# Gated cross-attention with a LoRA expert layer: the beginning reordered, the last product and the store in two halves

**Trace summary.** The page is one execution under the profiler, slowest core; times in us unless marked ns, Lnnn a source line. Parts: engine busy times, 40 slices in busy tenths (PEclk is TensorE's granted clock), DMA queues, the critical chain, the costliest instruction groups (busy, mean ns, idle before and its releaser), DMA issues.

```text
span 390.6 us, 7328 instructions; the slowest of 8 cores (386.0 to 390.6 us)
## 1 busy us (share of the span) xinstructions
PE 376.3 (96%) x2091; PEld 323.2 (83%) x2091; DVE 287.1 (74%) x433; ACT 230.3 (59%) x389; POOL 264.8 (68%) x203
## 2 busy tenths in 40 slices
PE   6899899999999999999999999999999999999986
PEld 6899599878988999877988989987988989868672
DVE  0685869886888449876888449876898369989952
ACT  2366538863974427863975428863884438859510
POOL 0103816996599827997589727998589719998901
PEclk9699999999999999999999999999999999999999
DMA  7953031012300050013310051012410030070000
GB/s 177 318 194 111 27 107 29 14 44 107 129 7 3 0 215 29 4 52 108 110 28 2 0 210 34 3 54 74 143 29 0 3 107 2 15 284 3 1 2 27
DMA packets 6919, 27.38 MB, mean 70 GB/s; under 512 B 1120, under 2 KB 1632, under 8 KB 4704
## 3 DMA queue, kind: packets, MB, share of 16 engines
q1 hardware_dynamic: 6880, 26.92, 20.6%
HBM read 26.65 MB, written 0.26 MB: 69 GB/s over the span
## 4 chain that ended last, share of the span: by engine, by line
PE 89%; DVE 4%; issue 3%; ACT 2%; DMA 2%; DVEq 0%; ACTq 0%; SPq 0%
PE psum L1177 28%; PE psum L1179 27%; PE psum L1178 27%; PE psum L1226 5%; DVE running_max L813 2%; DMA ctx_raw<-in_ctxT 2%; ACT scoresT L509 1%; PE psum L1505 1%; PE psum L1500 0%; ACT ctx_hi L470 0%; DVE acc L874 0%; PE psum L1513 0%; DVE f_out L1169 0%; DVE row_sum L847 0%; DVE v_lo L801 0%
## 5 line engine op out<-in xcount | busy, mean ns | idle before, releaser
L391 POOL TENSOR_TENSOR pT_lo<-scoresT,pT_hi 128x512 fp32r<-128x512 f32 (+1 forms) x104 | 132.8, 1299 | 54.4 <-ACT pT_hi L548 54.1
L509 ACT ACTIVATE scoresT<-psum 128x512 f32<-128x512 f32 (+1 forms) x104 | 60.2, 594 | 29.8 <-PE psum L1179 24.8
L813 DVE TENSOR_TENSOR running_max<-psum,running_max 128x512 f32<-128x512 f32 (+1 forms) x88 | 60.6, 689 | 15.8 <-ACT scoresT L509 11.0
L532 ACT ACTIVATE scoresT<-scoresT 128x1024 f32<-128x1024 f32 (+1 forms) x64 | 56.2, 893 | 25.4 <-DVE scoresT L825 24.7
L548 ACT ACTIVATE pT_hi<-scoresT 128x512 fp32r<-128x512 f32 (+1 forms) x104 | 63.5, 627 | 7.9 <-PE psum L1179 5.3
L825 DVE TENSOR_TENSOR scoresT<-scoresT,psum 128x1024 f32<-128x1024 f32 (+1 forms) x64 | 62.4, 1013 | 6.7 <-PE psum L1226 6.7
L841 DVE TENSOR_TENSOR psum<-psum,scoresT 128x512 f32<-128x512 f32 x88 | 61.2, 695 | 5.1
L1177 PE MATMUL psum<-wv_hi,ctx_lo 128*128 128x256 f32 (+1 forms) x208 | 59.0, 284 | 0.0
L1179 PE MATMUL psum<-wv_hi,ctx_hi 128*128 128x256 f32 (+1 forms) x208 | 58.5, 281 | 0.0
L1178 PE MATMUL psum<-wv_lo,ctx_hi 128*128 128x256 f32 (+1 forms) x208 | 58.3, 280 | 0.0
L1177 PE MATMUL psum<-ctx_hi,wk_lo 128*128 128x384 f32 (+1 forms) x128 | 47.0, 367 | 3.8 <-DVE ctx_lo L773 3.8
(11 more groups left out here) (142 smaller groups left out, 703.5 us busy)
## 6 DMA issues: line engine op xcount, KB each, us to landing
wq_raw<-in_Wq SPq DMA_DIRECT2D x8, 1024.0 KB, 4.9
wo_raw<-in_Wo SPq DMA_DIRECT2D x7, 1024.0 KB, 4.9
ctx_raw<-in_ctxT SPq DMA_DIRECT2D x6, 384.0 KB, 9.4
wk_raw<-in_Wk SPq DMA_DIRECT2D x8, 256.0 KB, 2.7
wv_raw<-in_Wv SPq DMA_DIRECT2D x4, 512.0 KB, 3.7
last_wo_raw<-in_Wo SPq DMA_DIRECT2D x1, 1024.0 KB, 5.8
WbT<-in_WbT SPq DMA_DIRECT2D x1, 1024.0 KB, 8.3
ctx_raw<-in_ctxT SPq DMA_DIRECT2D x2, 449.0 KB, 14.2
```

The lines of the kernel that those rows point to most:

```text
L391: pool.tensor_tensor(lo[0:n, :], sT[0:n, kt, :], f32(hi[0:n, :]), ALU.subtract)\
L509: act.activation(sT[0:n, kt, :], bank(kt % S_RING)[0:n, :], ACT.Copy).then_inc(s_ev, 1)
L532: act.activation(part, part, ACT.Exp).then_inc(ex_s, 1)
L813: dve.tensor_tensor(rmax[0:n, :], bank(kt % S_RING)[0:n, :], so_far, ALU.max).then_inc(mx_s, 1)
```

**Timings so far.**

| | before |
|---|---|
| median time, us (3 runs, 389.74 to 391.17) | 390.92 |
| time of the profiled execution, us | 392.17 |
| span of its slowest core (core 1), us | 390.6 |
| spans of all cores, us | 386.0 to 390.6 |
| busy share of TensorE / VectorE / GpSimd / ScalarE | 96 / 74 / 68 / 59% |
| core 1, 8 to 12 us: TensorE busy, granted clock | 1.04 us, 0.82 |
| core 1, 12 to 18 us: TensorE busy, granted clock | 6.00 us, 0.55 |
| core 1, 100 to 140 us: TensorE busy, granted clock | 40.00 us, 1.00 |

**Reference program.**

```
x = x + tanh(g_xattn) * xattn(layernorm(x), ctx)    # 32 query heads, 8 key/value groups of 128, 1601 keys, out @ Wo + bo
x = x + tanh(g_ffn) * ffn(layernorm(x))
# ffn: router over 8 experts, softmax, top 2 renormalised
#      h = (xf . A_stack) * combine ; out = xf @ W_base.T + b_base + 2 * (h . B_stack)
```

**Change tried.** The beginning: TensorE's warming transposes are 30, then a wait for the first half of the first context chunk, then 10 more (36 without a wait before). ScalarE splits the first key weights ahead of the context, no longer after its first part. The first value weights are loaded in two halves with a semaphore each. The load of x moves behind the second context chunk, its transposes on TensorE behind the second chunk of keys. The end: base layer, product with BT, output operation and store work on two halves of 256 columns; the second half has PSUM bank 5. The order of the pieces in the eight groups is changed on all engines; no piece is added or dropped there. The diff, cut to its core:

```diff
@@ sync
         for c in range(NCH):
             for i in range(CTX_LOADS):
                 load_ctx(c, i)
-                if (c, i) == (1, 0):
-                    sp.dma_start(xin[:, :], x).then_inc(x_ld, 16)
             if c == 0:
-                sp.dma_start(wv_raw[:, :, :], Wv[0]).then_inc(wv_ld, 16)
+                for i in range(2):
+                    half = slice(2 * i, 2 * i + 2)
+                    sp.dma_start(wv_raw[:, half, :], Wv[0][:, half, :]).then_inc(wv0_ld[i], 16)
                 sp.dma_start(biases[:, :], biases_d).then_inc(bias_ld, 16)
             elif c == 1:
+                sp.dma_start(xin[:, :], x).then_inc(x_ld, 16)
                 sp.dma_start(wq_raw[:, :, :], Wq[0]).then_inc(wq_ld, 16)
...
-        sp.wait_ge(f_fin, 1)
-        sp.dma_start(out, f_o[:, :]).then_inc(f_st, 16)
-        sp.wait_ge(f_st, 16)
+        for i in range(2):
+            half = slice(i * DM // 2, (i + 1) * DM // 2)
+            sp.wait_ge(f_fin, i + 1)
+            sp.dma_start(out[:, half], f_o[:, half]).then_inc(f_st, 16)
+        sp.wait_ge(f_st, 32)
@@ scalar
-        ctx_hi(*CTX_UNITS[0])
         first_wk_hi()
-        for i in range(1, 4):
+        for i in range(0, 4):
             ctx_hi(*CTX_UNITS[i])
...
@@ vector
-        dve.wait_ge(f_mm, 1)
         dve.wait_ge(f_x1b_s, 1)
         dve.wait_ge(f_tgr, 1)
-        dve.scalar_tensor_tensor(f_o[:, :], bank(2), tgr[:, :], f_x1b[:, :], ALU.mult, ALU.add)\
-           .then_inc(f_fin, 1)
+        for i in range(2):
+            half = slice(i * DM // 2, (i + 1) * DM // 2)
+            dve.wait_ge(f_mm, i + 1)
+            dve.scalar_tensor_tensor(f_o[:, half], bank(2 if i == 0 else 5, DM // 2), tgr[:, :], f_x1b[:, half],
+                                     ALU.mult, ALU.add).then_inc(f_fin, 1)
@@ tensor
         pe.wait_ge(id_rdy, 2)
-        keep_warm(36)
+        keep_warm(30)
+        pe.wait_ge(ctx_ld[0][0], 16)
+        keep_warm(10)
 
         keys(0, 0)
         for kt in range(0, 3):
             value_tile(0, kt)
+        keys(0, 1)
+        value_tile(0, 3)
         x_transposes()
-        keys(0, 1)
-        for kt in range(3, 6):
+        for kt in range(4, 6):
             value_tile(0, kt)
         query(0)
...
         def base_layer(k):
-            nc.tensor.matmul(bank(2), f_xT[:, k, :], WbT[:, k, :], start=k == 0, stop=False)
+            for i in range(2):
+                half = slice(i * DM // 2, (i + 1) * DM // 2)
+                nc.tensor.matmul(bank(2 if i == 0 else 5, DM // 2), f_xT[:, k, :], WbT[:, k, half],
+                                 start=k == 0, stop=False)
...
-        nc.tensor.matmul(bank(2), f_hT[:, :], BT[:, :], start=False, stop=True).then_inc(f_mm, 1)
+        for i in range(2):
+            half = slice(i * DM // 2, (i + 1) * DM // 2)
+            nc.tensor.matmul(bank(2 if i == 0 else 5, DM // 2), f_hT[:, :], BT[:, half],
+                             start=False, stop=True).then_inc(f_mm, 1)
```

More of the change, by code:

```diff
@@ L186, in build @@
     last_wo_ld = sem("last_wo_loaded")
+    wv0_ld = [sem(f"first_wv_half{i}_loaded") for i in range(2)]
     bias_ld = sem("biases_loaded")
@@ L399, in split_wv @@
             if pair < KVH // 2:
-                split(wv_raw, wv, wv_ld, wv_hi_s, wv_split, pair - 1, pair)
+                split(wv_raw, wv, wv_ld, wv_hi_s, wv_split, pair - 1, pair - 1)
         def split_wq(g, i):
@@ L422, in _ @@
             if g % 2 == 0:
+                for i in range(0, 2):
+                    split_wo(g, i)
+                for kt in range(0, 13):
+                    p_lo(g, kt)
+                split_wk(g + 2)
+                split_wv(g // 2 + 1)
+                for i in range(0, 2):
+                    split_wq(g + 2, i)
+            else:
                 split_wo(g, 0)
-                for kt in range(0, 4):
+                for kt in range(0, 7):
                     p_lo(g, kt)
-                split_wo(g, 1)
-                for kt in range(4, 13):
+                split_wk(g + 2)
+                for kt in range(7, 10):
                     p_lo(g, kt)
                 split_wq(g + 2, 0)
[L430 to L434, removed]
-                    p_lo(g, kt)
[L436 to L441, removed]
+                for kt in range(10, 13):
+                    p_lo(g, kt)
                 split_wo(g, 1)
@@ L445, in _ @@
         g = KVH - 2
+        split_wo(g, 0)
         p_lo(g, 0)
-        for i in range(0, 2):
-            split_wo(g, i)
+        split_wo(g, 1)
         for kt in range(1, 13):
@@ L582, in _ @@
         k_hi(0, 0)
-        ctx_hi(*CTX_UNITS[4])
+        for i in range(4, 6):
+            ctx_hi(*CTX_UNITS[i])
         v_hi(0, 0)
-        ctx_hi(*CTX_UNITS[5])
+        for i in range(0, 3):
+            first_wq_hi(i)
         x_hi()
-        for i in range(0, 4):
-            first_wq_hi(i)
+        ctx_hi(*CTX_UNITS[6])
         v_hi(0, 1)
+        first_wq_hi(3)
         k_hi(0, 1)
+        for i in range(7, 9):
+            ctx_hi(*CTX_UNITS[i])
         load_function_table()
-        for i in range(6, 8):
-            ctx_hi(*CTX_UNITS[i])
         q_copy(0)
         tanh_gates()
+        q_hi(0)
+        ctx_hi(*CTX_UNITS[9])
+        for kt in range(0, 2):
+            evict(0, kt)
         v_hi(0, 2)
-        q_hi(0)
-        for i in range(8, 10):
-            ctx_hi(*CTX_UNITS[i])
         k_hi(0, 2)
-        for kt in range(0, 3):
+        for kt in range(2, 4):
+            evict(0, kt)
+        k_hi(0, 3)
+        for kt in range(4, 12):
             evict(0, kt)
         v_hi(0, 3)
[L604 to L607, removed]
+        evict(0, 12)
         for g in range(KVH - 2):
@@ L611, in _ @@
                 q_copy(g + 1)
[L612 to L616, removed]
+                for c in range(0, 2):
+                    k_hi(g + 1, c)
                 q_hi(g + 1)
                 k_hi(g + 1, 2)
-                p_hi(g, 1)
-                for b in range(2, 4):
+                for b in range(0, 3):
                     exp(g, b)
-                p_hi(g, 2)
                 k_hi(g + 1, 3)
-                for kt in range(3, 5):
+                for kt in range(0, 3):
                     p_hi(g, kt)
+                exp(g, 3)
+                for kt in range(3, 6):
+                    p_hi(g, kt)
+                evict(g + 1, 0)
                 v_hi((g + 1) // 2, 4)
-                evict(g + 1, 0)
-                for b in range(4, 6):
+                exp(g, 4)
+                evict(g + 1, 1)
+                for b in range(5, 7):
                     exp(g, b)
-                for kt in range(5, 8):
+                for kt in range(6, 9):
                     p_hi(g, kt)
[L632 to L637, removed]
                 exp(g, 7)
-                p_hi(g, 10)
                 for kt in range(2, 4):
                     evict(g + 1, kt)
[L642 to L645, removed]
+                p_hi(g, 9)
+                v_hi((g + 1) // 2, 5)
+                p_hi(g, 10)
+                evict(g + 1, 4)
+                p_hi(g, 11)
+                v_hi((g + 1) // 2, 6)
+                evict(g + 1, 5)
+                p_hi(g, 12)
+                evict(g + 1, 6)
                 inverse_rows(g)
@@ L651, in _ @@
             else:
+                k_hi(g + 1, 0)
                 exp(g, 0)
-                k_hi(g + 1, 0)
+                q_copy(g + 1)
                 p_hi(g, 0)
[L655 to L659, removed]
+                for b in range(1, 3):
+                    exp(g, b)
                 k_hi(g + 1, 1)
+                for kt in range(1, 3):
+                    p_hi(g, kt)
+                k_hi(g + 1, 2)
@@ L687, in _ @@
[L687 to L691, removed]
+                evict(g + 1, 3)
+                k_hi(g + 1, 3)
+                exp(g, 6)
+                p_hi(g, 7)
+                evict(g + 1, 4)
+                for kt in range(8, 11):
+                    p_hi(g, kt)
+                v_hi((g + 1) // 2, 0)
+                evict(g + 1, 5)
+                exp(g, 7)
+                evict(g + 1, 6)
@@ L693, in _ @@
+                for kt in range(11, 13):
+                    p_hi(g, kt)
+                for kt in range(7, 11):
+                    evict(g + 1, kt)
+                inverse_rows(g)
+                v_hi((g + 1) // 2, 1)
+                o_hi(g)
+                for kt in range(11, 13):
+                    evict(g + 1, kt)
+                for u in range(2, 4):
+                    v_hi((g + 1) // 2, u)
         g = KVH - 2
@@ L695, in _ @@
         exp(g, 0)
+        k_hi(g + 1, 0)
+        exp(g, 1)
         p_hi(g, 0)
[L697 to L703, removed]
+        k_hi(g + 1, 1)
+        p_hi(g, 1)
+        exp(g, 2)
+        q_hi(g + 1)
+        k_hi(g + 1, 2)
+        exp(g, 3)
+        for kt in range(2, 4):
             p_hi(g, kt)
-        q_hi(g + 1)
-        for kt in range(3, 5):
-            p_hi(g, kt)
+        exp(g, 4)
+        p_hi(g, 4)
         k_hi(g + 1, 3)
-        for b in range(4, 6):
```

(227 more changed lines are left out.)

84 lines of the change are left out of this document (35 added, 49 removed).

**Forecast.** TensorE, busy for 96% of the span, was taken to bound the kernel. 390.92 us less 4.0 for the beginning and 0.3 for the output gave 386.6 us, 8 times in 10 between 383.5 and 390.3 us.

**Outcome.** Faster: a run takes 0.66% less time than it did.

| | before | after |
|---|---|---|
| median time, us (10 runs each) | 390.21 (389.24 to 391.17) | 387.58 (386.62 to 388.75) |
| ratio | | 0.9934, 95% interval 0.992 to 0.9948 |
| time of the profiled execution, us | 392.17 | 388.14 |
| spans of its cores, us | 386.0 to 390.6 | 383.6 to 386.6 |

The account below looks back on a forecast made before the run.

Parts of the forecast that it names:

- an earlier start passes on to the end one for one: TensorE's chain: whatever starts it earlier, or lets it run at full clock, shortens the end by the same amount.
- the table load and the key weights would be done when the context lands: Beginning, ScalarE: the table load, 1.28 us, and the split of the key weights are over when the context lands.
- the slowest core would come down to the level of a core at full clock: Beginning: earlier start plus kept clock bring the slowest core to core 7's level, some 4 us less.
- the earlier first product by itself gives 1.5 to 2 us: Beginning, TensorE: the earlier start counts 1.5 to 2 us, and alone is left where the clock drops all the same.
- ten warming transposes behind the wait would help to keep the clock: Beginning, TensorE: they shorten the idle stretch before the first product; the clock counts about 2 us on cores losing it.
- the output in halves gives 0.3 us: End: the output operation's first half runs under the second product, about 0.3 us less; a second store issue costs a little.
- the new order of the groups comes to nothing: Steady groups: put at nothing, as TensorE has hardly any waits there to remove and new ones may come.
- The strongest way to a longer time: Seven rearranged groups: TensorE waits some 0.7 us each while the clock still drops at the beginning; 393.5 us, slower 0.09.

**Why the prediction was right or wrong.**

The forecast was 386.6 us, between 383.5 and 390.3 us; measured were 387.58 us, down from 390.21 us (ratio 0.9934, 0.992 to 0.9948). The time lies in the range, the direction held; the gain was 2.6 us where 4.3 us were forecast.

The main cause of the outcome is one line of ScalarE's list: the split of the first key weights stands ahead of the context's. In the kernel before, ScalarE's function table load (1.28 us) and the split of the key weights (0.6 us) began only when the context had landed, and stood between it and the first product. With that line alone put into the kernel before, the time fell from 390.10 to 388.85 us (ratio 0.9957, 0.9939 to 0.9976), and with that line alone put back in the changed kernel it rose from 387.58 to 389.25 us (ratio to the kernel before 0.9964 in place of 0.9934). By medians and ratios the line is worth 1.2 to 1.7 us of the 2.6 us. The line acts on the slowest cores: on those whose context lands late the first product moved from over 11 us to 9.55 us at the latest, and a lowered TensorE clock, found on a third of the cores before, was left on 6 of 72 (52 of 144 in the kernel before of the same series).

Point by point:

- That TensorE bounds the kernel and an earlier start passes on to the end one for one: right in kind, not one for one. With the whole beginning alone the time fell by 1.9 us (390.77 to 388.83 us). But in the kernel before, core 6 starts its first product 2.14 us after core 5 (8.93 us), its granted clock at 1.00 from 8 to 24 us, and reaches the transposes of the first running maximum only 0.29 us after it (47.72 us). The timeline of TensorE on core 6:

```profile
11.07 0.41 PE L1177 MATMUL psum<-ctx_hi,wk_lo 128*128 128x384 f32 x1 [2.93 <-DVE ctx_lo L773]
...
48.01 0.60 PE L1226 MATMUL psum<-ident,running_max 128*128 128x128 f32 x4
```

Core 5 waits again after its first product, 0.40 us for the low half of the value weights and 0.69 us for the normalised x; core 6, starting later, waits for neither.

- That the table load and the key weights would be done when the context lands: right where it lands late. On four cores of the changed kernel ScalarE then waited 0.49 to 0.73 us for the context; on the other four it was there first, and its split began right behind that of the weights.
- That the slowest core would come down to the level of a core at full clock, some 4 us: this term was mis-sized, and it is the step that failed. It measured 1.9 us, with the whole beginning alone. The 4 us came from one pair of cores in one execution, 390.6 against 386.0 us. Over 26 runs of the kernel before a core with a lowered clock spanned 388.3 us, one at full clock 386.5 us, so the step between them is 1.8 us. And the lowered clock did not go away: in 5 of 10 runs of the changed kernel one core or a few still had it, and these runs took 388.22 us in the median. The 5 runs without it took 386.68 us, close to the forecast, but partly by luck: the sum started from 390.92 us, where ten runs have 390.21 us; it took off 4.0 us for the beginning, of which these runs leave 2.8 us, and 0.3 us for the output, which gave 0.7 us.
- That the earlier first product by itself gives 1.5 to 2 us: too much, and nothing for the cores whose context lands early. With the one line alone their first product came about 1 us earlier, but the median span at full clock stayed (386.25 us, 386.3 us before): TensorE then waited for the second half of the context's first chunk (1.04 us on core 3 of that run). The 0.9 us that the whole beginning takes off a core at full clock therefore comes from its other parts (x behind the second chunk of context and of keys, the value weights in two halves, the order of the splits); which of them was not tried one by one.
- That ten warming transposes behind the wait would help to keep the clock: wrong. With 36 transposes and no wait, as before, the changed kernel took 387.23 us, with a lowered clock on 3 of 56 cores. On the cores whose context lands early the ten transposes even hold up the first product, which starts at 8.45 to 9.19 us with them and at 7.70 to 8.27 us without; the time does not show it.
- That the output in halves gives 0.3 us: right in kind, too small. With this part alone the spans at full clock fell by 0.7 us (the time: 389.64 us, ratio 0.998, 0.996 to 1.0). The overlap of the output operation with the second half of the product gave 0.4 us (the operation ends 1.63 us after the product's start, before 2.01 us). The store in two halves, expected to give a little of that back, gave 0.3 us more: the wait for it took 1.7 us before and 1.4 us after. That this is because only half the bytes wait for the last issue was not tried.
- That the new order of the groups comes to nothing: right. That order alone took 390.26 us, ratio 1.0 (0.9974 to 1.0026); the groups got 0.4 to 0.55 us longer and the stretch behind them 0.2 to 0.3 us shorter. The strongest way to a longer time, 0.7 us of new waits in each group, did not happen.

What TensorE did before the clock fell where it still does is seen on core 4 of the changed kernel, in stretches of 1 us (length; busy time of TensorE, its weight load, VectorE, ScalarE and GpSimd; granted clock, share of the DMA engines, GB/s):

```profile
8.00:9.00 1.00, 1.00 (x10) 1.00 (x8) 0.28 (x1) 0.00 (x0) 0.00 (x0) 1.00 0.98 247
9.00:10.00 1.00, 0.50 (x3) 0.18 (x2) 0.00 (x0) 0.59 (x2) 0.00 (x0) 1.00 1.00 301
10.00:11.00 1.00, 0.26 (x2) 0.29 (x3) 0.96 (x2) 0.44 (x2) 0.00 (x0) 1.00 0.88 291
11.00:12.00 1.00, 1.00 (x6) 0.71 (x5) 0.42 (x2) 1.00 (x2) 0.21 (x1) 1.00 0.93 349
12.00:13.00 1.00, 0.55 (x5) 0.55 (x5) 1.00 (x3) 0.97 (x3) 0.51 (x1) 0.90 1.05 336
13.00:14.00 1.00, 1.00 (x6) 1.00 (x6) 0.96 (x2) 0.81 (x2) 0.00 (x0) 0.50 1.07 346
...
16.00:17.00 1.00, 1.00 (x9) 1.00 (x9) 0.53 (x3) 0.00 (x0) 0.11 (x1) 0.89 0.93 227
```

TensorE stands idle for 1.25 us between 9 and 11 us, for the low half of the context, and for 0.45 us between 12 and 13 us, for that of the value weights, while the DMA engines are busy all the time; the clock goes from 2.4 to 1.2 GHz (1.00 to 0.50) in the thirteenth microsecond and is back in the seventeenth. The Trainium skill ("TensorE: Matmul & The Clock Gate", section "What's actually happening") says that the clock is set by how busy the engine has been and takes only two levels; the rows agree on the levels, 1.00 and 0.50, and mixtures where the change falls inside a row. Idle time alone does not decide it: in the run with 36 transposes and no wait, core 2 stood idle for 1.39 us ahead of its first product and for 0.75 us ahead of the value products, and kept 1.00. So why the one core loses its clock and the other does not stays open. That the loads now set the pace of this beginning is seen; that an order of loads exists which would fill these gaps was not tried.

**What to carry to other kernels.**

Look at what the first operation of ScalarE waits for: the table load waits with it (on core 1 it started at 7.58 us behind the context and at 4.29 us behind the key weights), so put an operation first whose data come early. A time that is the slowest of several cores is set by the cores that have bad luck, so read the spans and clocks of all cores over all runs, and take the price of a lowered clock from medians, not from one pair of cores. An earlier start passes on only as far as the next load: where that one comes at its old time, the gain ends there.

**What the runs showed of the hardware.**

In each pair of cores (0 and 1, 2 and 3, 4 and 5, 6 and 7) one gets the first half of its context early and the other late, and which one it is changes. The start of the table load shows it where the load waits for the context, in the kernel before, with the halves alone, with the order alone, and with the line put back (us, core 0 to 7):

| | 0 | 1 | 2 | 3 | 4 | 5 | 6 | 7 |
|---|---|---|---|---|---|---|---|---|
| before | 5.25 | 7.58 | 7.35 | 5.30 | 7.32 | 4.96 | 7.10 | 5.33 |
| halves alone | 5.82 | 7.16 | 5.74 | 7.32 | 7.68 | 5.17 | 7.13 | 5.42 |
| order alone | 7.45 | 5.29 | 5.41 | 7.45 | 7.19 | 5.34 | 5.49 | 7.40 |
| line put back | 5.13 | 7.46 | 6.77 | 5.38 | 5.34 | 7.65 | 7.63 | 5.73 |

Of the 16 late ones 9 had a mean clock under 0.998 in these profiles, of the 16 early ones none. The Trainium skill ("HBM Reference", section "Specifications (TRN2)") says that the two cores of a domain share its bandwidth; that one of them is served first fits this, but no run here took the other core of a pair away, so the cause is argued and not shown.

A late start has not one price: 7 of the 16 late cores kept a mean clock of 0.998 or more. In the kernel before, core 6 stood idle for 2.93 us ahead of its first product and had a granted clock of 1.00 from 8 to 18 us; core 1 stood idle for 2.96 us and had 0.55 from 12 to 18 us.
